# Counting edges: who loads a group's half-block number, and how often one-hots are signalled

**Profile.** The page is one execution under the profiler, slowest core; times in us unless marked ns, Lnnn a source line. Parts: engine busy times, 40 slices in busy tenths (PEclk is TensorE's granted clock), DMA queues, the critical chain, the costliest instruction groups (busy, mean ns, idle before and its releaser), DMA issues. The chain is left out here.

```text
span 2506.7 us, 32919 instructions
## 1 busy us (share of the span) xinstructions
PE 1799.0 (72%) x10354; PEld 1257.8 (50%) x10355; DVE 1129.1 (45%) x2397; ACT 607.6 (24%) x1228; POOL 566.2 (23%) x591
## 2 busy tenths in 40 slices
PE   1333934446999979533999991299999999747991
PEld 1111411114888855313999991245555555724660
DVE  8000234344666647580000002378888888332222
ACT  1000212213555533201121210233333332301230
POOL 5774000001111002003000004044444443021114
PEclk9655955556999989655999996689999999868995
DMA  5001080001100030306766602233333333057874
GB/s 138 7 17 28 7 308 0 0 0 25 24 19 16 1 95 1 134 6 191 238 229 202 231 19 88 75 97 105 106 104 105 107 105 93 6 191 222 258 214 140
DMA packets 133307, 247.63 MB, mean 99 GB/s; under 512 B 41030, under 2 KB 58538, under 8 KB 128876
## 3 DMA queue, kind: packets, MB, share of 16 engines
q1 hardware_dynamic: 85580, 160.77, 20.6%
q0 software_dynamic: 47648, 85.82, 11.8%
HBM read 195.45 MB, written 50.96 MB: 98 GB/s over the span
## 5 line engine op out<-in xcount | busy, mean ns | idle before, releaser
L1865 PE MATMUL acc<-prod,ohy 128*64 128x256 f32 x1176 | 295.9, 388 | 0.0
L1826 POOL DMA_INDIRECT rows<-up_dram,idx x196 | 211.1, 1077 | 272.7 <-DVE prod L2027 269.4
L569 PE MATMUL ps<-ohS,ohD 128*128 128x512 f16 (+1 forms) x392 | 119.8, 460 | 148.8 <-DVE ohS L548 126.2
L1868 PE MATMUL acc<-prod,ohy 128*64 128x256 f32 x784 | 211.4, 392 | 0.0
L1865 PEld LDWEIGHTS acc<-prod,ohy 128*64 128x64 f32 x1176 | 144.9, 136 | 129.1 <-issue 70.9
L2027 DVE TENSOR_TENSOR prod<-w_ps,rows 128x768 f32<-128x768 f32 x196 | 185.8, 948 | 0.0
L360 PE MATMUL ps<-FT,Wqkv 128*128 128x512 f32 (+1 forms) x192 | 94.0, 611 | 125.8 <-issue 125.7
L1667 DVE TENSOR_SCALAR FT<-y_ps,b2T 128x188 f32<-128x188 f32 x32 | 13.2, 414 | 352.5 <-PE y_ps L1616 352.5
L237 POOL DMA_INDIRECT rec_dram<-recs,pos x157 | 154.6, 985 | 69.9 <-issue 48.9
L1604 PE MATMUL hid_ps<-FT,W 128*128 128x188 f32 x1024 | 168.5, 326 | 0.7 <-ACT FT L1641 0.7
L1604 PEld LDWEIGHTS hid_ps<-FT,W 128*128 128x128 f32 x1024 | 166.0, 193 | 0.9 <-issue 0.9
(11 more groups left out here) (348 smaller groups left out, 3093.9 us busy)
## 6 DMA issues: line engine op xcount, KB each, us to landing
W<-in_L_ffn_w SPq DMA_DIRECT2D x16, 4096.0 KB, 23.1
bankW_sp<-in_L_ffn_W_sp SPq DMA_DIRECT2D x2, 4096.0 KB, 19.6
bankW_fq<-in_L_ffn_W_fq SPq DMA_DIRECT2D x16, 512.0 KB, 9.3
xin<-zeros SPq DMA_DIRECT2D x31, 256.0 KB
QF<-q_dram SPq DMA_DIRECT2D x20, 250.0 KB, 4.1
xin_sp<-zeros SPq DMA_DIRECT2D x18, 256.0 KB
xin_fq<-zeros SPq DMA_DIRECT2D x18, 256.0 KB
xe<-xin_sp SPq DMA_DIRECT2D x18, 256.0 KB, 4.8
```

What stands on the lines that cost most here:

```text
L569: last = nc.tensor.matmul(ps[:, bass.ds(region + c0, cn)], ohD[:, slot, :], ohS[:, slot, c0:c0 + cn], start=False, stop=False, skip_group_ ...
L1826: pool.indirect_dma_start(out=rows[:, t, :], out_offset=None, in_=up_dram, in_offset=bass.IndirectOffsetOnAxis(ap=idx[:, par, t:t + 1], ax ...
L1865: upper = lambda m: nc.tensor.matmul(acc[0:HALFB, bank, :].rearrange("p (b c) -> p b c", c=MUL)[:, m:4:3 - m, :], oh[:, 1 + m, :], pr[:, 1 ...
L1868: lower = lambda q: nc.tensor.matmul(acc[HALFB:128, bank, 256 * q:256 * (q + 1)], oh[:, 0, :], pr[:, 0:3:2, :] if q == 0 else pr[:, 3:5, : ...
```

**Old kernel.**

| What | Before |
|---|---|
| median time (3 runs) | 2504.6 us (2503.83 to 2518.21) |
| profiled execution: its time | 2508.35 us |
| profiled execution: its span | 2506.7 us |
| PE matmuls of the count, first and last start | 326.8 and 583.4 us |
| one-hots of the destination on DVE, first and last start | 325.8 and 574.5 us |
| two groups' first matmuls, one after the other | 441.99 and 444.43 us |
| the same one loop turn later (four groups to a turn) | 446.87 and 449.69 us |
| 440 to 480 us: busy PE, DVE, ACT | 19.18, 16.21, 12.09 us |
| granted TensorE clock in that stretch | 0.50 of full speed |

**Reference program.**

```python
e = jnp.einsum('ehd,ehd->eh', k[src], q[dst]) / np.sqrt(DK).astype(np.float32)
m = jax.ops.segment_max(e, dst, num_segments=n)
ex = jnp.exp(e - m[dst])
z = jax.ops.segment_sum(ex, dst, num_segments=n)
attn = ex / z[dst]
a = jax.ops.segment_sum(attn[:, :, None] * v[src], dst, num_segments=n)
```

**Patch.** DVE loads the half block's number and waits for the cleared region, ahead of a group's one-hots. PE loads the region's column alone, without bounds. The one-hots raise their semaphore once for each group, and PE waits for it once for each group and signals two tiles at once.

```diff
 def one_hots(g, k):
     n = EPP * g
-
+    turn = dve.value_load(turnI[0:1, bass.ds(g + 1, 1)], min_val=1, max_val=BLOCKS)
+
+    dve.wait_ge(evicted, turn)
+    dve.sem_inc(tick, 1)
     dve.wait_ge(counted, n + EPP)
...
     for t in range(EPP):
-        nc.vector.tensor_scalar(ohS[:, EPP * k + t, :], nodes16[:], halfS[:, bass.ds(n + t, 1)],
-                                None, ALU.is_equal).then_inc(hot, 1)
+        last = nc.vector.tensor_scalar(ohS[:, EPP * k + t, :], nodes16[:], halfS[:, bass.ds(n + t, 1)],
+                                       None, ALU.is_equal)
+    last.then_inc(hot, 1)
...
 def sums(g, k):
-    region = pe.value_load(regionI[0:1, bass.ds(g + 1, 1)], min_val=0, max_val=REGION * (REGIONS - 1))
-    turn = pe.value_load(turnI[0:1, bass.ds(g + 1, 1)], min_val=1, max_val=BLOCKS)
-
-    pe.wait_ge(evicted, turn)
+    region = pe.value_load(regionI[0:1, bass.ds(g + 1, 1)])
+
+    pe.wait_ge(hot, g + 1)
     pe.sem_inc(tick, 1)
     for t in range(EPP):
         slot = EPP * k + t
-        pe.wait_ge(hot, EPP * g + t + 1)
-        pe.sem_inc(tick, 1)
         for c0, cn in PARTS:
             last = nc.tensor.matmul(ps[:, bass.ds(region + c0, cn)], ohD[:, slot, :],
                                     ohS[:, slot, c0:c0 + cn], start=False, stop=False, skip_group_check=True)
-        last.then_inc(counted, 1)
+    last.then_inc(counted, EPP)
```

**Predicted.** The prediction took PE's sequencer to bound the count, not DVE's one-hots. Taking the load (0.7 us) and two waits off PE was put at 0.85 us a group, 83 us over 98 groups: 2424 us, between 2402 and 2455.

**Effect.** Change in run time: -2.9%.

The changed kernel takes 2435.8 us (median of 10 runs, 2427.28 to 2441.03) against 2507.6 us before (10 runs, 2503.83 to 2518.21). The ratio is 0.9705, with a 95% interval of 0.9687 to 0.9724: faster by 2.95%, or 72 us.

What follows compares the result with a forecast made beforehand.

Steps and rivals of the forecast that it cites:

- the milder bad case: In the count, DVE's load only partly hidden under its one-hots: 2.1 us a group, about 2465 us; no chance of its own.
- The forecast of 1.2 to 1.5 us a group for DVE: In the count, DVE with the load mostly overlapping its one-hots (0.43 + 0.67 us) stays below PE's new 1.6 us.
- The feared case: In the count, DVE's load waits for its one-hots, 2.4 us in a row: DVE limits, about 2505 us; no own chance.
- the 0.85 us a group: In the count, PE's sequencer sheds the 0.7 us load and two of three waits, each 0.05 us and register work.

**Why the prediction was right, and where its sizes were off.**

The kernel became faster because one of two register loads, with its check and its wait, left PE's sequencer. With that alone moved to DVE the kernel took 2422.8 us against 2510.9 us, 88 us less; with only the signals between DVE and PE reduced to one a group it took 2481.7 us, 29 us less. The whole change brought 72 us (2435.8 against 2507.6), within the range that was forecast (2402 to 2455) and 12 us above the likeliest value of 2424. (83 us off the median of 2504.6 us then known gives 2421 us, and the milder bad case of 2.1 us a group gives 2471 us in place of 2465, by the forecast's own figures.)

The length of the count, from the first to the last start of its weight loads in one profile of each kernel, shows the parts:

| Kernel | Count, us | Against before |
|---|---|---|
| before | 256.2 | |
| the load moved to DVE, alone | 167.3 | -88.9 |
| one signal a group, alone | 224.7 | -31.5 |
| the whole change | 180.7 | -75.5 |
| the whole change with the load's bounds kept | 149.5 | -106.7 |
| the whole change with the load on DVE done twice | 214.0 | -42.2 |

**Right: PE's sequencer was the bound, not DVE.** The profile put 126 us of PE's idle time down to DVE's one-hots. The prediction didn't follow it, since DVE's last one-hot began 9 us ahead of the last matmul and DVE itself idled for PE (1.8 us by the row that it read, which is the group behind the loop's jump; 1.4 us in most groups). With only the load moved and every one-hot and signal left as it was, a group fell from 2.44 to 1.52 us. Here the wait put down to DVE, whose event came last, was that of PE's own sequencer, which reached the wait only then.

**Right: DVE hides the load.** In the changed kernel DVE's load and check run from 441.7 to 442.3 us, under one-hots that run from 441.30 to 442.31 us. The forecast of 1.2 to 1.5 us a group for DVE holds for most of the count: where DVE ran at its own pace, in the kernel with the load's bounds kept, its groups followed each other by 1.3 to 1.4 us. The feared case, load and one-hots one after the other for 2.4 us, came only at the start of the count, where loads took up to 1.2 us and DVE's first groups began 1.7 to 2.4 us apart; in its first 45 us PE waited for DVE eight times, for 8.4 us in all, beside its wait for the first group, and not once after that. Waiting for the cleared region was free on DVE, as forecast: no idle time of the changed kernel's DVE is put down to ACT. But the slack was small: with the load done twice DVE needed 1.95 us a group and the kernel took 2471.5 us, 36 us more.

**Off: the 0.85 us a group that the change takes off PE.** Inside a loop turn it was 2.44 - 1.68 = 0.76 us, and 72 us in place of 83. Two terms were worth more than they were put at, and a third, against the gain, was missing:

- The load with its check was put at 0.7 us, and the two waits that go, the one behind the load and one for one-hots, at about 0.15 us together. Load, check and their wait alone were worth 88.9 / 98 = 0.91 us a group. The trace of the kernel before shows about that length, 1.0 us, from the load's index at 443.1 us to the register work of the next wait at 444.1 us.
- The wait for one-hots, so put at less than 0.1 us, was worth more. Alone the signals brought 31.5 / 98 = 0.32 us, because the count and wait between a group's two tiles kept the sequencer from starting the next group's load: 0.4 us behind the first matmul, and 0.1 us without it.
- The price of loading the column without bounds was not in the sum at all. The checks moved from the load (98) to the matmuls (392) and kept the next group's index back until 0.65 us behind the first matmul, in place of 0.2 us. With the bounds kept, everything else as changed, the kernel took 2404.1 us, ratio 0.9574 (0.9547 to 0.96) against 0.9705: leaving the bounds out cost some 32 us.

That the total came within 12 us is in part luck: the two terms together were too small by 37 us (120.4 against 83), and the missing price of the bounds took 31 us back (106.7 against 75.5).

The parts don't quite add up: -88.9 - 31.5 makes -120.4 us, and with the bounds kept it was -106.7 us. In that kernel PE waits for DVE's one-hots 44 times, for 27.9 us in all between 345 and 500 us, so DVE's pace of 1.3 us a group begins to set the end; PE's matmuls alone are close to it, with 2.55 us for two groups without a gap where the clock was the slower one. That this accounts for all of the 14 us was not tested.

The Trainium skill gives a floor of about 600 ns for a `tensor_load` (DMA: Bandwidth & Descriptors, Latency and other measured facts). The traces show less for the instruction, 0.30 us in most of the count, and the measurement decides; it is 0.7 us from its index to the end of its check, and 0.91 us a group went with it and its wait.

**What to carry to other kernels.**

An engine that idles ahead of each of its short jobs may be bound by its own sequencer: list the loads, register work, checks and waits by line, and compare their length with the idle time, before believing the engine that the wait is put down to. A load into a register, and a wait on it, belong on an engine that has both slack and queued work to hide them under; moved there one load was nearly free, and a second cost 36 us. Look at what becomes of the bounds on a loaded register from which addresses are worked out: here they cost one check a load, and their absence one for each of four uses.

**What the runs showed of the hardware that was not expected.**

A wait in the middle of a group of matmuls cost more here than its own 51 ns, although PE was busy on the matmuls all the while: with its register work it held back the load behind it, by 0.3 us a group.

A register load took 0.30 us in most of the count, but mostly two to four times that in its first 40 us, while the core's DMA moved 394 GB/s (326 to 360 us; from 370 to 400 us it moved nothing). DVE's load in the changed kernel, from 350 to 360 and from 380 to 400 us:

```profile
L541 DVEq TENSOR_LOAD <-turnI x5: 695/941/1027, 350.2 to 358.1; - x5
...
L541 DVEq TENSOR_LOAD <-turnI x12: 301/306/315, 380.0 to 399.2; - x12
```

PE's loads show the same there, in the kernel before (671 to 1233 ns from 350 to 360 us) and after. That the DMA traffic is the cause was not tested.

With the bounds kept, the granted clock of TensorE rose within the count, to a mean of 0.67 of full speed from 440 to 480 us, where it was 0.50 in every other kernel of this study. That is, part of the stretch ran at 2.4 GHz and the rest at 1.2 GHz. The stretch in the changed kernel and then in the one with the bounds kept (busy us and counts of PE, PEld, DVE, ACT, POOL, then the clock and the DMA share and GB/s), and the latter's matmuls on either side of such a rise:

```profile
440.00:480.00 40.00, 27.92 (x91) 9.20 (x92) 22.95 (x69) 11.84 (x15) 0.00 (x0) 0.50 0.00 0
...
440.00:480.00 40.00, 29.13 (x112) 11.52 (x110) 26.89 (x81) 5.62 (x7) 0.00 (x0) 0.67 0.00 0
```

```profile
445.38 2.04 PE L570 MATMUL ps<-ohS,ohD 128*128 128x512 f16 x8 [0.21 <-issue]
...
448.39 0.71 PE L570 MATMUL ps<-ohS,ohD 128*128 128x512 f16 x4 [0.98 <-DVE ohS L551]
...
451.17 1.22 PE L570 MATMUL ps<-ohS,ohD 128*128 128x512 f16 x4 [0.42 <-DVE ohS L551]
```

A group's four matmuls take 0.71 us at 448.39 and again 1.22 us at 451.17. The rise falls into the eight matmuls at 445.38, which took 2.04 us; ahead of it PE had run two groups without a gap for 2.54 us and idled 0.21 us. Ahead of the fall it idled 0.98 us and then 0.60 us. The faster clock brought that stretch little, since its matmuls then waited for DVE: groups began 1.32 and 1.43 us apart at the faster clock (436.87, 438.19 and 439.62 us), and two groups took 3.01 and 2.75 us at the slower one (from 439.62 to 442.63 and to 445.38 us).
